# One of eight heads taken out of the row gather and computed as a masked dense product

### What is the reference?

```python
def _pk(x, Wq_pk, pk_keys):
    q = (x @ Wq_pk).reshape(b, n, P, HEADS, DIM_KEY).transpose(2, 0, 1, 3, 4)
    sim = jnp.einsum('pbnhd,pkhd->pbnhk', q, pk_keys)        # 2 x 64 similarities per head
    scores, idx = jax.lax.top_k(sim, PK_TOPK)                # 16 of 64 in each half
    index = (idx[0][..., :, None] + idx[1][..., None, :] * NUM_KEYS).reshape(b, n, HEADS, 256)
    score = (scores[0][..., :, None] + scores[1][..., None, :]).reshape(b, n, HEADS, 256)
    final_scores, pk_idx = jax.lax.top_k(score, FINAL_TOPK)  # 16 of the 256 sums
    return jax.nn.softmax(final_scores, axis=-1), jnp.take_along_axis(index, pk_idx, axis=-1)
...
kv_scores, indices = _pk(x, Wq_pk, pk_keys)
ind = indices + jnp.arange(HEADS)[None, None, :, None] * NUM_KV
k = jnp.einsum('bnhk,bnhkd->bnhd', kv_scores, keys_table[ind])
v = jnp.einsum('bnhk,bnhkd->bnhd', kv_scores, values_table[ind])
```

### What was edited?

The eighth head is no longer gathered. Its 4096 table rows are loaded once into SBUF as 32 slices of 128 rows (dense_tab), and its sums are 32 accumulating products with a weight matrix dense_w of 4096 rows by 113 tokens. An entry of that matrix is the product of two exponentials, one for each half of the key, kept where the pair is one of the 16 chosen ones. VectorE finds the mask from counts: for every key of either half a number made from the rank under which it was chosen and from how many of the 16 pairs use each rank; TensorE adds the two numbers of each pair of keys with a 0/1 matrix (pick_key), and a comparison with 16 gives the mask. The exponentials of the first half are split into three bf16 parts, turned, and copied over the rows with another 0/1 matrix (pick_row).

The 16 of 128 partitions of a gather that the eighth head filled are now lent: of every eight tokens, the first seven each carry one head of the eighth in them. So 99 gathers serve 113 tokens, in chunks of 14, 14, 14, 14, 11, 11, 11 and 10. Seven small matmuls (with the constant lend) move row numbers and weights of the lending token to its neighbours. The key search gets two more steps at the end of a turn: in the first of them VectorE makes the counts, in the second TensorE and VectorE make the masked weights, four slices at a time, in two pairs of PSUM banks. Some buffers share memory with others, to make room, and the copy of the sums (copy_sums) reads the new arrangement.

```diff
-CHUNKS = [16] * 4 + [13, 12, 12, 12]
+RH = H - 1
+GP = RH * TOP
+LEND = 8
+NB = NK * NK // 128
+TILES = [t for t in range(T) if t % LEND != LEND - 1]
+CHUNKS = [14] * 4 + [11, 11, 11, 10]
...
-          L K L L K L K T L K T L K K T L K"""
+          L K L L K L K T L K T L K K T L K K K"""
...
+            own_rows = table[RH * NK * NK:H * NK * NK, :].rearrange("(j m i) d -> i j m d", i=2, m=NB)
+            for i in range(2):
+                sp.dma_start(dense_tab[i * NK:(i + 1) * NK, :, :], own_rows[i]).then_inc(dense_in, 16)
...
-                    for t in range(STARTS[c], STARTS[c] + n):
+                    for j in range(STARTS[c], STARTS[c] + n):
+                        t = TILES[j]
                         g.indirect_dma_start(
-                            out=G[:, t, :], out_offset=None, in_=table,
+                            out=G[:, j, :], out_offset=None, in_=table,
                             in_offset=bass.IndirectOffsetOnAxis(ap=rows[:, p, t:t + 1], axis=0)
                         ).then_inc(gathered[c], 16)
...
@@ VectorE, keys
+                v.tensor_scalar(top_less[:, :], topv[:, :, RH, 0], -1.0, None,
+                                ALU.mult).then_inc(*den_v.of("top_less"))
...
+                e0 = e01[:, 0, :].rearrange("t (g k) -> t g k", g=2)
+                v.wait_ge(*den_a.at(b, "e01"))
+                v.tensor_copy(e_parts[:, :, 1, :], e0).then_inc(*den_v.of("hi"))
+                v.wait_ge(*den_v.at(b, "hi"))
+                v.tensor_tensor(e_rest[:, :, :], e0, e_parts[:, :, 1, :], ALU.subtract).then_inc(*den_v.of("rest"))
+                v.wait_ge(*den_v.at(b, "rest"))
+                v.tensor_copy(e_parts[:, :, 2, :], e_rest[:, :, :]).then_inc(*den_v.of("mid"))
+                v.wait_ge(*den_v.at(b, "mid"))
+                v.tensor_tensor(e_rest[:, :, :], e_rest[:, :, :], e_parts[:, :, 2, :],
+                                ALU.subtract).then_inc(*den_v.of("last"))
+                v.wait_ge(*den_v.at(b, "last"))
+                v.tensor_copy(e_parts[:, :, 3, :], e_rest[:, :, :]).then_inc(*den_v.of("lo"))
...
-                hit4 = hit[:, :, :].rearrange("t (h s) r -> t h s r", h=H)
+                hit4 = hit[:, :, :].rearrange("t (h s) r -> t h s r", h=RH)
...
-                v.tensor_tensor(found[:, 0, :], flat[:, :], W('head_base')[0:T], ALU.add).then_inc(*key_v.of("rows_f"))
+                v.tensor_tensor(vals[:, 0, 0:GP], flat[:, :], W('head_base')[0:T], ALU.add).then_inc(*key_v.of("rows_f"))
...
-                v.tensor_tensor(wts[:, :].rearrange("t (h s) -> t h s", h=H), wexp[:, :, :],
-                                wrec[:, :].unsqueeze(2).to_broadcast([T, H, TOP]), ALU.mult).then_inc(*key_v.of("wts"))
+                v.tensor_tensor(vals[:, 1, 0:GP].rearrange("t (h s) -> t h s", h=RH), wexp[:, 0:RH, :],
+                                wrec[:, 0:RH].unsqueeze(2).to_broadcast([T, RH, TOP]),
+                                ALU.mult).then_inc(*key_v.of("wts"))
+                v.tensor_scalar(e1n[:, :, :], e01[:, 1:2, :].to_broadcast([T, 2, NK]), wrec[:, RH:H], None,
+                                ALU.mult).then_inc(*den_v.of("e1n"))
                 yield
...
                                 ALU.mult).then_inc(*key_v.of("spread"))
+                v.tensor_copy(e1T[:, :], wide_bank[:, 128:128 + T]).then_inc(*den_v.of("e1T"))
+                yield
+
+                v.tensor_tensor(same_rank, fa[:, 0, GP:PAIRS].unsqueeze(1).to_broadcast([T, TOP, TOP]),
+                                W('iota16')[0:T].unsqueeze(2).to_broadcast([T, TOP, TOP]),
+                                ALU.is_equal).then_inc(*den_v.of("same_rank"))
+                v.tensor_scalar(rank_w[:, 1, :], W('iota16')[0:T], -1.0, float(TOP), ALU.mult, ALU.add)
+                v.wait_ge(*den_v.at(b, "same_rank"))
+                v.tensor_reduce(rank_w[:, 0, :], same_rank, AX.X, ALU.add).then_inc(*den_v.of("count"))
+                v.wait_ge(*den_v.at(b, "count"))
+                v.tensor_tensor(same_key, topf[:, :, RH, :].unsqueeze(2).to_broadcast([T, 2, NK, TOP]),
+                                W('iota64')[0:T].unsqueeze(1).unsqueeze(3).to_broadcast([T, 2, NK, TOP]),
+                                ALU.is_equal).then_inc(*den_v.of("same_key"))
+                v.wait_ge(*den_v.at(b, "same_key"))
+                v.tensor_tensor(same_key, same_key, rank_w.unsqueeze(2).to_broadcast([T, 2, NK, TOP]),
+                                ALU.mult).then_inc(*den_v.of("ranked"))
+                v.wait_ge(*den_v.at(b, "ranked"))
+                v.tensor_reduce(counts[:, :, :], same_key, AX.X, ALU.add).then_inc(*den_v.of("counts"))
+                yield
+
+                v.wait_ge(*den_v.at(b, "e1T"))
+                if not first(b):
+                    v.wait_ge(*den_p.at(b - 1, "sum"))
+                for u in range(NB // 4):
+                    kept, e0s = dense_banks[u % 2]
+                    part = dense_w[:, 4 * u:4 * u + 4, :]
+                    v.wait_ge(*den_p.at(b, f"pair{u}"))
+                    v.scalar_tensor_tensor(out=part, in0=kept[:, 0:4 * T].rearrange("p (n t) -> p n t", n=4),
+                                           scalar=float(TOP), in1=e1T[:, :].unsqueeze(1).to_broadcast([128, 4, T]),
+                                           op0=ALU.is_gt, op1=ALU.mult).then_inc(*den_v.of(f"e1_{u}"))
+                    v.wait_ge(*den_v.at(b, f"e1_{u}"))
+                    v.tensor_tensor(part, part, e0s[:, 0:4 * T].rearrange("p (n t) -> p n t", n=4),
+                                    ALU.mult).then_inc(*den_v.of(f"w{u}"))
...
@@ ScalarE, keys and copy_sums
+                a.wait_ge(*den_v.at(b, "top_less"))
+                for q in range(2):
+                    ins = a.activation(e01[:, q, :], sims[:, q * H + RH, :], ACT.Exp, bias=top_less[:, q:q + 1])
+                ins.then_inc(*den_a.of("e01"))
...
+                a.wait_ge(*den_p.at(b, "partsT"))
+                a.activation(partsT[:, :, :], mix_bank[:, 0:2 * T].rearrange("p (g t) -> p g t", g=2),
+                             ACT.Copy).then_inc(*den_a.of("partsT"))
...
+                a.wait_ge(*key_p.at(b, "lend"))
+                a.activation(vals[:, :, GP:PAIRS], wide_bank[0:T, 0:2 * TOP].rearrange("t (v s) -> t v s", v=2),
+                             ACT.Copy).then_inc(*key_a.of("lend"))
+                yield
+                a.wait_ge(*den_p.at(b, "countsT"))
+                a.activation(countsT[:, :], row_bank[0][:, 0:T], ACT.Copy).then_inc(*den_a.of("countsT"))
...
-                        a.activation(kvT[:, :, t0:t1],
-                                     head_bank[half][:, 0:(t1 - t0) * H].rearrange("p (t h) -> p h t", h=H),
-                                     ACT.Copy).then_inc(*sum_a.of(("low", "high")[half]))
+                        n = (t1 - t0) // LEND
+                        own = kvT[:, 0:RH, t0:t0 + n * LEND].rearrange("p h (k c) -> p h k c", c=LEND)
+                        sums = head_bank[half][:, 0:n * LEND * H].rearrange("p (k c h) -> p k c h", c=LEND, h=H)
+                        a.activation(own[:, :, :, 0:RH], sums[:, :, 0:RH, 0:RH].rearrange("p k c h -> p h k c"), ACT.Copy)
+                        ins = a.activation(own[:, :, :, RH], sums[:, :, 0:RH, RH].rearrange("p k c -> p c k"), ACT.Copy)
+                        if half == 1:
+                            a.activation(kvT[:, 0:RH, T - 1], head_bank[1][:, n * LEND * H:n * LEND * H + RH], ACT.Copy)
+                            ins = a.activation(kvT[:, RH, :], dense_sum, ACT.Copy)
+                        ins.then_inc(*sum_a.of(("low", "high")[half]))
...
@@ TensorE, mix, keys and add_rows
-                    t.wait_ge(*key_v.at(b - 1, "spread"))
+                    t.wait_ge(*den_v.at(b - 1, f"w{NB // 4 - 1}"))
...
-                for _ in range(13):
-                    yield
-                t.wait_ge(*key_v.at(b, "rows_f"))
+                for _ in range(8):
+                    yield
+                if first(b):
+                    t.wait_ge(setup_g, 4)
                 t.wait_ge(*key_a.at(b, "heads"))
+                t.wait_ge(*den_v.at(b, "lo"))
                 t.nop(nofuse=True)
-                t.transpose(mix_bank[:, 0:T], found[:, 0, :], ident[0:T, 0:T]).then_inc(*key_p.of("rows_turn"))
+                for g in range(2):
+                    ins = mm(mix_bank[:, g * T:(g + 1) * T], e_parts[:, g, :, :].rearrange("t c k -> t (c k)"),
+                             ident_bf[0:T, 0:T])
+                ins.then_inc(*den_p.of("partsT"))
+                for _ in range(6):
+                    yield
                 t.wait_ge(*key_v.at(b, "wts"))
                 t.nop(nofuse=True)
-                t.transpose(wide_bank[:, 0:T], wts[:, :], ident[0:T, 0:T]).then_inc(*key_p.of("wts_turn"))
-                yield
+                for c in range(RH):
+                    o = LEND - 1 - c
+                    ins = mm(wide_bank[0:T, 0:2 * TOP].rearrange("t (v s) -> t v s", v=2), W('lend')[0:T, o:o + T],
```

(107 more changed lines are left out.)

34 lines of the change are left out of this document (20 added, 14 removed).

### Where does the old version spend its time?

How to read it: one execution, slowest core, us unless ns; L and a number is a source line. 1 busy time by engine, 2 the same in 40 slices (tenths; PEclk the granted TensorE clock), 3 DMA queues, 4 the chain that set the end, 5 groups by cost and what they waited for, 6 DMA issues and landing times.

```text
span 9269.2 us, 126292 instructions
## 1 busy us (share of the span) xinstructions
PE 6264.1 (68%) x37248; PEld 5638.7 (61%) x37248; DVE 5158.6 (56%) x19847; ACT 2672.4 (29%) x6787; POOL 6860.5 (74%) x7236
## 2 busy tenths in 40 slices
PE   5766676676666666766766767667667666676664
PEld 4666665665666665656656656656566566566654
DVE  4565555555555655555555556555555555555551
ACT  3223233232232232322322322323223223233220
POOL 1777777777777777777777777777777777777776
PEclk7666666666666666667666666666666666666665
DMA  1212212122112122111211211211212212111111
GB/s 34 54 54 55 55 54 55 54 55 55 54 55 55 54 55 55 54 55 54 55 55 54 55 55 54 55 55 54 55 54 55 55 54 55 55 54 55 54 53 47
DMA packets 258040, 498.71 MB, mean 54 GB/s; under 512 B 133280, under 2 KB 141472, under 8 KB 257184
## 3 DMA queue, kind: packets, MB, share of 16 engines
q0 software_dynamic: 231424, 474.42, 18.6%
q1 hardware_dynamic: 18656, 13.92, 0.6%
q10 hardware_dynamic: 7296, 1.85, 0.1%
HBM read 487.86 MB, written 1.85 MB: 53 GB/s over the span
## 4 chain that ended last, share of the span: by engine, by line
POOL 68%; issue 23%; PE 5%; DVE 3%; ACT 1%; DMA 0%; POOLq 0%; DVEq 0%; ACTq 0%; SPq 0%
POOL G L368 68%; PE head_bank L912 2%; PE wide_bank L912 1%; PE text_bank L912 1%; PE row_bank L912 1%; DVE state L506 1%; DVE topi L582 0%; DVE left L569 0%; DVE topi L581 0%; DMA G<-table,rows 0%; DVE topv L563 0%; DVE topv L575 0%; PE mix_bank L912 0%; PE head_bank L1136 0%; POOLq L365 0%
## 5 line engine op out<-in xcount | busy, mean ns | idle before, releaser
L368 POOL DMA_INDIRECT G<-table,rows x7232 | 6860.3, 949 | 2380.1 <-issue 2197.7
L912 PE MATMUL head_bank<-spread,G 128*128 128x128 f32 x14464 | 2455.8, 343 | 1447.4 <-DMA G<-table,rows 1446.9
L912 PEld LDWEIGHTS head_bank<-spread,G 128*128 128x128 f32 x14464 | 2351.0, 256 | 1506.9 <-issue 1496.4
L912 PE MATMUL row_bank<-bc_parts,own_row 128*128 128x113 bf16 x4096 | 520.9, 294 | 432.7 <-DVE state L516 317.5
L912 PEld LDWEIGHTS row_bank<-bc_parts,own_row 128*128 128x128 bf16 x4096 | 362.4, 138 | 568.9 <-DVE state L516 394.5
L912 PE MATMUL text_bank<-hid,wide 128*128 128x77 f32 x2048 | 401.8, 358 | 274.9 <-ACT hid L764 274.9
L912 PEld LDWEIGHTS text_bank<-hid,wide 128*128 128x128 f32 x2048 | 355.8, 262 | 320.7 <-ACT hid L764 320.7
L869 ACT ACTIVATE kvT<-head_bank 128x512 f32<-128x512 f32 (+1 forms) x128 | 70.6, 552 | 1550.7 <-PE head_bank L912 1550.7
L912 PE MATMUL wide_bank<-state,wide 128*128 128x113 f32 x4096 | 512.9, 289 | 0.0
L912 PEld LDWEIGHTS wide_bank<-state,wide 128*128 128x128 f32 x4096 | 507.5, 207 | 0.0
L532 DVE TENSOR_TENSOR state<-state,row_bank 128x452 f32<-128x452 f32 x512 | 296.7, 621 | 308.1 <-PE row_bank L912 305.7
(11 more groups left out here) (174 smaller groups left out, 10504.4 us busy)
## 6 DMA issues: line engine op xcount, KB each, us to landing
G<-table,rows POOLq DMA_INDIRECT x7232, 2.5
xin<-patches SPq DMA_DIRECT2D x64, 108.0 KB, 2.4
wide<-wide_w SPq DMA_DIRECT2D x1, 3677.0 KB, 12.2
tok_i<-tokens SPq DMA_DIRECT2D x64, 38.5 KB, 2.9
fused<-res ACTq DMA_DIRECT2D x64, 28.2 KB
slim<-slim_w SPq DMA_DIRECT2D x1, 528.5 KB, 14.9
```

Source lines behind the costliest of these rows:

```text
L368: g.indirect_dma_start(out=G[:, t, :], out_offset=None, in_=table, in_offset=bass.IndirectOffsetOnAxis(ap=rows[:, p, t:t + 1], axis=0)).th ...
L912: return t.matmul(o, lhsT, rhs, start=start, stop=stop)
```

### What were the times without the change?

| | before |
|---|---|
| time, median of 3 runs | 9270.15 us (9269.48 to 9272.09) |
| the profiled execution's own time | 9271.08 us |
| span of its trace | 9269.2 us |
| GpSimd busy | 6860.5 us (74%) |
| TensorE matmuls busy | 6264.1 us (68%) |
| VectorE busy | 5158.6 us (56%) |
| ScalarE busy | 2672.4 us (29%) |
| chain that ended last, by engine | POOL 68%, issue 23%, PE 5%, DVE 3%, ACT 1% |
| granted TensorE clock, mean | 0.673 of full speed |

### Faster or slower?

New time over old: 1.0551, so slower.

The changed kernel takes 9789.6 us (median of four, 9722.8 to 9824.4), against 9271.0 us before: 1.0551 times the time by the means of the executions, with a 95% interval of 1.0495 to 1.0607.

What follows compares the result with a forecast made beforehand. VectorE's key-search chain, with GpSimd waiting, was to bound the kernel: 125.6 + 22.8 us a turn, so 9270 + 63 x 7.15 = 9720 us, less about 40 us at the end and 0.5 to 1 us a turn: 9640 us, range 9350 to 9820.

Steps and rivals of the forecast that it cites:

- The base and the added steps: Turn's chain through VectorE: about 125.6 us without gather stalls, plus 22.8 us added at the key search's end, about 148.4 us.
- counts on VectorE: End of key search: three operations over 2048 elements at 2.29 us and about 1 us of small ones, 7.9 us.
- turning and copying them, first mask product: End of key search, after the counts: turning and copying the counts and the first mask product take 2 us.
- masks: End of key search: eight dependent pairs over 452 elements at 0.621 us each operation, 10.4 us.
- split and small operations, less the shorter hit search: Key search: splitting and other small operations, less the shorter hit search, add 0.5 us a turn.
- shorter carry-over of the sums: In each turn, a shorter carry-over of sums gives back 0.5 us.
- The wait for the row numbers: Key search: the lending matmuls and their copy delay the rows by 2.5 us.
- The next tokens: VectorE's chain: 1.91 us of stall for the next tokens falls away along with the stalls behind gathers.
- TensorE at a higher clock: TensorE, slower right after its stalls, may without them give back some 0.5 to 1 us a turn.
- the end of the execution: After the turns: about 40 us less, as the last gathers no longer trail behind the rows.
- Dense products in TensorE's slack: TensorE: the 32 dense products per batch fall where it has slack.
- The other side: TensorE's stalls hold back more: gather-free turn 116 us, with 22.8 us 138.8 us, kernel near 9080 us; chance of faster 0.14.

Runs made afterwards that it cites:

- the kernel with GpSimd's late subtraction: Changed kernel, counts before row numbers, GpSimd subtracting keys for them only after VectorE's second comparison of ranks; 9246.9 us, 0.9974 times the time before.

### Why was the prediction right, and where its terms were off?

**The main cause.** The kernel before was paced by 113 gathers a batch (a batch is one sample's share of the work, done in one turn of the loop), 141.25 us a turn, but the limit behind them was close: with half of its gathers left out the old kernel took 8143.5 us, 124.89 us a turn. So the change could win 16.4 us a turn at most, and it put 24.0 us on the very chain, through VectorE and TensorE, that sets the turn then: 148.92 us in the profiled execution. Gathers had no part in it any more: the changed kernel with half of its gathers still took 149.18 us a turn, and GpSimd waited for row numbers in every batch.

**The base and the added steps, right.** The prediction took 125.6 us for a turn without gathers, from the stalls of VectorE behind them, and 22.8 us for what is added, 148.4 us together. Measured are 124.89 and 24.0 us, 148.92 us together. The pieces, per turn, from the profile after:

| piece | predicted us | measured us |
|---|---|---|
| counts on VectorE | 7.9 | 7.85 |
| turning and copying them, first mask product | 2 | 1.98 (127.0 / 64) |
| masks | 10.4 | 9.7 |
| wait for the lent row numbers | 2.5 | 4.44 (284.1 / 64) |
| split and small operations, less the shorter hit search | 0.5 | about 0.5 |
| shorter carry-over of the sums | -0.5 | not measured by itself |

The measured ones add up to 24.5 us, 0.5 us more than the turn grew. With the counts left out a turn was 6.45 us shorter than in the profiled execution, the fastest of four, and 7.4 us shorter than in the median one; with the masks left out it was 9.01 and 9.9 us. So both stand on the chain with the greater part of their time at least.

**The wait for the row numbers, too small.** The lending was taken for 2.5 us; VectorE waited 4.44 us. Not all of it is lending: with the lending left out the wait was still 2.58 us (165.1 / 64), because TensorE, in the trace, was still at its last products of gathered rows. That this wait and the counts could have shared their time was not seen in the prediction. With the counts made before the row numbers are copied, nothing else changed, the kernel took 9391.5 us in place of 9789.6 us: VectorE no longer waited for the row numbers, and its wait for the first mask product fell from 127.0 to 37.1 us in total.

**The next tokens, a wrong reading.** 1.91 us of waiting before the copy of the tokens was taken to fall away. It stayed: 56.9 us in total before, 69.9 us after, in 29 of 64 batches both times. The profile names nothing that it waits for; as it comes every second turn and the loop's body holds two, it is likely the jump back, which no run here tried apart. In the old kernel with half of its gathers it was 63.3 us, 1.0 us a turn. The base came out right all the same, and that was luck: other waits of VectorE, which the prediction had left as they were, got shorter without the gathers, the one before the centring of the text layers from 198.4 to 130.7 us in total, 1.06 us a turn, at a granted clock of 0.71 over the whole execution in place of 0.673.

**TensorE at a higher clock, wrong.** The prediction's sum was 9270 + 63 x 7.15 = 9720 us, less 40 us for the end of the execution, so 9680 us. The end came out as said: from the last row numbers to the end of the span it is 152.3 us, where it was 194.5 us. But the forecast took another 0.5 to 1 us a turn off, for a TensorE free of stalls, and said 9640 us. This step failed. The granted clock of the changed kernel's executions was 0.664 to 0.680, against 0.673 before: the stalls behind gathers went, and a wait of 9.3 us for the counts came. That wait alone isn't the reason, for without the counts it was gone and the granted clock was 0.673 all the same; the old kernel with half of its gathers, which has none of the added work, had 0.71. What holds the clock down in the changed kernel is open. It shows in the turns: some took 157.8 us at a granted clock of 0.62, others 146.7 us at 0.70, with the same 97 us of work on VectorE. The median, 9789.6 us, lies 110 us above the sum: 33 us by turns of 148.92 us in place of 148.4 us, 11 us by first row numbers that come later (187.0 us in place of 175.8 us), and 67 us by which the median execution is slower than the profiled one, at 0.671 or 0.672 in place of 0.680. With that the range, up to 9820 us, held narrowly; the slowest execution, 9824.4 us, lies outside it.

**Dense products in TensorE's slack, right.** The prediction gave the 32 dense products of a batch no time. With 31 of them left out the kernel took 9680.7 us, 0.4% below the fastest execution with all of them and 1.1% below the median one, at a granted clock of 0.657; at an equal clock they were not measured.

**The other side, refuted.** A turn of 116 us without gathers, which would have made the change a gain, was the strongest rival. The old kernel with half of its gathers took 124.89 us a turn, which leaves no room for it.

### What carries over to other kernels?

When work is taken from the engine that sets the pace, measure the limit behind it first; the cheapest way is the old kernel with half of that work left out, and what may be added is the difference, not what the busy shares leave free. VectorE was busy for 56% of the time here and had 16 us a turn to give. And an order that serves the old bottleneck (row numbers first) can be the wrong one for the new: turning it round gave back 4% here, and with part of the counts on GpSimd, at a time when VectorE runs operations that this doesn't hold up, the dense eighth head came to 0.9974 of the time before, and with the split there too to 0.9952.

### What did the runs show of the hardware that was not expected?

GpSimd's subtraction over 2048 elements (3.66 us) held up an operation of VectorE with one tensor and column scalars, 128 by 77 elements in SBUF, until it was done: 3.54 us in place of 0.33 us. This happened in all 25 batches in which the operation began during the subtraction, and each time it ended 0.06 us after it. An operation with two tensors in SBUF that began during the subtraction was held up in the same way, six times. Beside an operation with one input in PSUM and beside a reduction it held up nothing (2.02 us each, as without it). The Trainium skill's page "SBUF — State Buffer" (section "Who interferes with whom") calls the port pair that VectorE and GpSimd share an exclusive lock. The trace agrees: wherever in the subtraction the held operation began, it ended with it.

Where the hold-up fell mattered as much as its size: it came in every second turn only, so a kernel without it gained 1.55 us a turn and not the 3.2 us that one case in the timeline shows.

Turns of the loop come in two lengths in alternation: 139.9 and 143.4 us in the kernel with GpSimd's late subtraction, 146.7 and 150.2 us in the changed kernel, 147.0 and 150.0 us without the split, 136.5 and 140.0 us without the masks. In the first three the longer one holds a wait of VectorE of 2.3 to 2.7 us before the next tokens, once in the loop's body of two turns; without the masks that wait is 1.1 us at most, and the difference of 3.5 us stands all the same. Beside these come longer turns at a lower granted clock: 157.8 us at 0.62 in the changed kernel, 147 us at 0.63 to 0.64 without the masks. Leaving 1 to 2 us of work out on VectorE or before it (the split, the lending) gave 0.6 us a turn against the fastest execution of the changed kernel and 1.7 us against the median one. What ties the turns to these lengths, beyond the place of that wait, and what brings the longer ones, is open.
